# Sampled attention: step selectors with a table of row differences, half of them written as signs by ScalarE

## What was changed

Selectors become steps: an entry says whether the place is at or above the row, as +0.5 or -0.5 (VectorE, first half of a unit) or +1 or -1 (ScalarE's Sign, second half, in four parts; its results are halved when they are copied out). The table holds differences of neighbouring rows, made by one more matmul per batch with the matrix `steps`; its last row is the sum that takes out the halves.

```diff
 # vector
-nc.vector.tensor_scalar(v, v, row_of[0:S2 + 1, :], None, ALU.is_equal).then_inc(s1["hot"], 1)
+nc.vector.tensor_scalar(v, v, row_of[0:S2 + 1, :], 0.5, ALU.is_ge, ALU.subtract).then_inc(s1["hot"], 1)
 chosen(0)
-chosen(1)
 raw_positions(1)
 chosen(2)
-chosen(3)
 ...
     weights(n)
     outputs(n)
-    if 2 * n + 5 < 2 * N_UNITS:
-        chosen(2 * n + 5)
 # scalar
+def signs(n, lo, hi):
+    m_ = 2 * n + 1
+    act.wait_ge(s1[f"in{m_ % 4}"], 16 * (m_ // 4 + 1))
+    width = POINTS * HALF // 4
+    for part in range(lo, hi):
+        v = ring[m_ % 4].rearrange("j r n -> j (r n)")[:, part * width:(part + 1) * width]
+        ins = nc.scalar.activation(v, v, ACT.Sign, bias=half_row[0:S2 + 1, :])
+    if hi == 4:
+        ins.then_inc(s1["signs"], 1)
 ...
+act.wait_ge(s1["steps"], 1)
+signs(0, 0, 4)
 for n in range(N_UNITS):
     b, g = n // 4, n % 4
-    if n:
-        exps(n - 1)
     for t in range(NT):
+        if n and t == 2:
+            exps(n - 1)
         taken(n, t)
+        if n + 1 < N_UNITS and t >= 2:
+            signs(n + 1, *((0, 1) if t == 2 else (1, 4)))
 # taken, for t >= 2: the two copies become three, with a scale
+nc.scalar.activation(keys, src[:, :, :, 0:2 * HD], ACT.Copy, scale=0.5)
+nc.scalar.activation(values[:, 0], of_values[:, 0], ACT.Copy, scale=0.5)
+nc.scalar.activation(values[:, 1], of_values[:, 1], ACT.Copy, scale=0.5).then_inc(s1["out"], 1)
 # table_step, s == 1
+src = arrived("df", b)[0:S2 + 1, :]
+nc.scalar.copy(table[b][:, 0, :, :].rearrange("j h c -> j (h c)"), src).then_inc(s1["tab"], 1)
+nc.scalar.copy(raw_table, src).then_inc(free7_act, 1)
 # tensor
+def differences(b):
+    k7 = take("df", b)
+    pe.wait_ge(s1["rest"], 3 * b + 1)
+    if b == 0:
+        pe.wait_ge(s1["steps"], 1)
+    nc.tensor.matmul(ps[0:S2 + 1, k7, :], steps, raw_table, start=True, stop=True).then_inc(turn7, 1)
 # fetched
-if t % 2 == 0:
-    pe.wait_ge(s1["hot"], m_ + 1)
+if t == 0:
+    pe.wait_ge(s1["hot"], n + 1)
+if t == 2:
+    pe.wait_ge(s1["signs"], n + 1)
 # gpsimd, once, before the first table
+ch.link(nc.gpsimd.tensor_scalar(half_row, row_of[:, :], -1.0, 0.5, ALU.mult, ALU.add))
+ch.link(nc.gpsimd.memset(steps, 0.0))
+for fill, base, step in ((1.0, 0, -1), (-1.0, 1, -1)):
+    ch.link(nc.gpsimd.affine_select(out=steps, in_=steps, compare_op=ALU.not_equal, fill=fill, base=base,
+                                    pattern=[[step, S2 + 1]], channel_multiplier=1))
+nc.gpsimd.affine_select(out=steps, in_=steps, compare_op=ALU.not_equal, fill=1.0, base=-S2,
+                        pattern=[[-2 * S2, S2 + 1]], channel_multiplier=1).then_inc(s1["steps"], 1)
```

More of the change, by code:

```diff
@@ L617, in build @@
         s1 = {n: sem("s1_" + n) for n in ("pad", "from", "fix", "tab", "rest", "kept", "in0", "in1", "in2", "in3",
-                                          "hot", "pv", "out", "shift", "w", "vw", "o")}
+                                          "hot", "signs", "pv", "out", "shift", "steps", "o")}
         k = {n: sem("k_" + n) for n in ("stats", "mean", "rstd", "xn", "turn", "xnT", "sim", "seen", "idx", "dot", "act", "hv", "added")}
@@ L2704, in sampled_attention @@
             se = [carve(NT, POINTS) for _ in range(2)]; sums = [carve(NT * HG) for _ in range(2)]
+            steps = carve(S2 + 1, rows=S2 + 1); half_row = carve(1)
             got = bs0[:, :]
@@ L2726, in sampled_attention @@
             uses = []
-            in_six = [("kv", 0), ("q", 0), ("off", 0), ("ln", 1), ("qt", 1), ("kv", 1), ("off", 2), ("off", 3), ("rt", 1), ("rt", 2), ("lg", 0), ("lg", 1),
+            in_six = [("kv", 0), ("q", 0), ("off", 0), ("df", 0), ("ln", 1), ("qt", 1), ("kv", 1), ("off", 2), ("off", 3), ("rt", 1), ("rt", 2), ("lg", 0), ("lg", 1),
                       ("lg", 2), ("lg", 3), ("pl", 2)] + [("o", b) for b in range(B)] + [("y", b) for b in range(3)]
             bank_of = {(name, b): 6 if (name, b) in in_six else 7
-                       for name in ("kv", "ln", "q", "qt", "off", "low", "rt", "lg", "pl", "o", "y") for b in range(B)}
+                       for name in ("kv", "ln", "q", "qt", "off", "df", "low", "rt", "lg", "pl", "o", "y") for b in range(B)}
             def plan(*key):
@@ L2739, in sampled_attention @@
                 if b == 0:
-                    plan("low", 0)
+                    plan("df", 0); plan("low", 0)
             for b in range(B):
@@ L2749, in sampled_attention @@
                     plan("o", b - 1)
+                if b + 1 < B:
+                    plan("df", b + 1)
                 if b + 2 < B:
@@ L2853, in table_step @@
                         pool.wait_ge(s1["tab"], 3 * b + s)
+                        if s == 1:
+                            pool.wait_ge(free7_act, emptied(place["df", b])[0])
                         nc.gpsimd.tensor_tensor(raw_table, raw_table, table[b][:, s - 1, :, :].rearrange("j h c -> j (h c)"),
@@ L2980, in tensor @@
                     if b == 0:
+                        differences(0)
                         lower(0)
@@ L2993, in tensor @@
                             outputs_turned(b - 1)
+                        if (g, t) == (1, 1) and b + 1 < B:
+                            differences(b + 1)
                         if (g, t) == (1, 2) and b + 2 < B:
@@ L3052, in table_step @@
                         ins.then_inc(free7_act, 1)
+                    elif s == 1:
+                        src = arrived("df", b)[0:S2 + 1, :]
+                        nc.scalar.copy(table[b][:, 0, :, :].rearrange("j h c -> j (h c)"), src).then_inc(s1["tab"], 1)
+                        nc.scalar.copy(raw_table, src).then_inc(free7_act, 1)
                     else:
@@ L3063, in taken @@
                     M = POINTS * 2 * HD
[L3064 to L3068, removed]
+                    keys = gk[n % 2][:, M * t:M * t + M].rearrange("p (k r e) -> p k r e", k=2, r=2 * NK)
+                    values = gv[n % 2][:, M * t:M * t + M].rearrange("p (k e r s) -> p k r e s", k=2, e=HD, s=2)
+                    of_values = src[:, :, :, 2 * HD:4 * HD].rearrange("p k r (e s) -> p k r e s", s=2)
+                    if t < 2:
+                        nc.scalar.copy(keys, src[:, :, :, 0:2 * HD])
+                        nc.scalar.copy(values, of_values).then_inc(s1["out"], 1)
+                    else:
+                        nc.scalar.activation(keys, src[:, :, :, 0:2 * HD], ACT.Copy, scale=0.5)
[10 more added lines that the diff above has]
+                        ins.then_inc(s1["signs"], 1)
                 def exps(n):
```

## What the kernel has to compute

```python
loc_x = jnp.mod(ref + off + loc, sign_lens[:, None, None, None])
xg = loc_x / (key_len - 1) * 2.0 - 1.0
ix = ((xg + 1.0) * key_len - 1.0) / 2.0
x0 = jnp.floor(ix)
dx = ix - x0
i0 = x0.astype(jnp.int32); i1 = i0 + 1
w0 = (1.0 - dx)[..., None]; w1 = dx[..., None]
sk = 0.5 * (w0 * _gather_pad0(Kh, i0) + w1 * _gather_pad0(Kh, i1))
sv = 0.5 * (w0 * _gather_pad0(Vh, i0) + w1 * _gather_pad0(Vh, i1))
scores = jnp.einsum('bhqd,bhqkd->bhqk', Qh / math.sqrt(HD), sk)
attn = jax.nn.softmax(scores, axis=-1)
ctx = jnp.einsum('bhqk,bhqkd->bhqd', attn, sv)
```

## Baseline

| | |
|---|---|
| median of 3 runs | 1663.13 us (1655.1 to 1670.1) |
| profiled execution, its own time | 1674.48 us |
| its span | 1672.0 us |
| busy in the span: TensorE matmuls, VectorE, ScalarE, GpSimd | 1123.6, 1042.1, 524.1, 587.0 us |
| mean granted TensorE clock | 0.784 |
| first and last start of the gather matmuls (line 2953) | 656.0 and 900.6 us |

### One profiled run, no edit

One profiled execution on the slowest core, in us unless ns is written; L12 is line 12 of the kernel. 1 busy time (PEld: TensorE's weight loads), 2 busy tenths in 40 slices (PEclk: granted clock), 3 DMA queues, 4 the chain that ended last, 5 costly groups with the idle time before them and its releaser, 6 DMA issues. The chain is left out here.

```text
span 1672.0 us, 26006 instructions
## 1 busy us (share of the span) xinstructions
PE 1123.6 (67%) x9324; PEld 733.6 (44%) x9324; DVE 1042.1 (62%) x2995; ACT 524.1 (31%) x1045; POOL 587.0 (35%) x680
## 2 busy tenths in 40 slices
PE   1467988787868964556463399788648987856510
PEld 0333434343347963556463288433337943322200
DVE  2455676767643435999999466455434445668896
ACT  0123434443424532222221133144314513423300
POOL 7033323223341551101032544201345521256674
PEclk9978889998879985555555599888958997867665
DMA  4920000000032224444260112230002210022232
GB/s 118 314 69 1 1 1 1 1 1 13 11 101 70 71 77 113 101 113 113 64 153 14 42 58 61 67 110 1 17 27 63 72 59 13 11 79 81 83 102 73
DMA packets 74245, 106.19 MB, mean 64 GB/s; under 512 B 11501, under 2 KB 55712, under 8 KB 71616
## 3 DMA queue, kind: packets, MB, share of 16 engines
q1 hardware_dynamic: 59968, 72.16, 16.0%
q0 software_dynamic: 14144, 32.32, 6.4%
HBM read 77.10 MB, written 27.33 MB: 62 GB/s over the span
## 5 line engine op out<-in xcount | busy, mean ns | idle before, releaser
L856 POOL DMA_INDIRECT y_d<-arena,goal x138 | 132.6, 961 | 174.1 <-DVE arena L939 100.6
L1694 DVE CUSTOM_DVE_ANT_0 arena<-ps,far 128x512 f32<-128x512 f32 (+3 forms) x256 | 116.6, 488 | 64.3 <-PE ps L1379 62.6
L2033 POOL DMA_INDIRECT wide<-in_w_ud,arena x128 | 130.1, 1016 | 75.2 <-DVE arena L2064 38.8
L2953 PE MATMUL ps<-wide,arena 78*128 78x32 bf16 x3840 | 110.6, 187 | 47.7 <-ACT wide L3066 34.1
L2953 PEld LDWEIGHTS ps<-wide,arena 78*128 78x128 bf16 x3840 | 109.4, 104 | 54.3 <-ACT wide L3066 38.0
L1015 PEld LDWEIGHTS ps<-arena 128*128 128x128 f32 (+1 forms) x1012 | 123.3, 191 | 4.1
L1015 PE MATMUL ps<-arena 128*128 128x128 f32 (+1 forms) x1012 | 123.6, 274 | 0.0
L1296 POOL TENSOR_SCALAR_AFFINE_SELECT arena<-arena 128x520 f32<-128x520 f32 (+1 forms) x64 | 41.1, 654 | 154.9 <-ACT arena L1567 154.8
L1567 ACT ACTIVATE arena<-ps 128x1024 f32<-128x1024 f32 x80 | 78.4, 1022 | 50.9 <-PE ps L1400 50.6
L1379 PE MATMUL ps<-fr 32*128 32x256 f32 (+3 forms) x256 | 84.1, 409 | 14.1 <-DVE arena L1694 11.0
L1006 PE MATMUL ps<-arena 128*128 128x256 f32 x368 | 89.7, 387 | 1.6 <-DVE arena L915 1.6
(11 more groups left out here) (514 smaller groups left out, 2570.2 us busy)
## 6 DMA issues: line engine op xcount, KB each, us to landing
arena<-low_d SPq DMA_DIRECT2D x32, 780.0 KB
xs_d<-zrow SPq DMA_DIRECT2D x1, 10320.0 KB, 39.8
arena<-xs_d SPq DMA_DIRECT2D x69, 129.0 KB, 2.1
arena<-y_d SPq DMA_DIRECT2D x16, 256.0 KB, 3.3
arena<-in_w SPq DMA_DIRECT2D x2, 1408.0 KB
y_d<-arena,goal POOLq DMA_INDIRECT x138
wide<-in_Wfc SPq DMA_DIRECT2D x1, 2048.0 KB, 11.9
wide<-in_Wproj SPq DMA_DIRECT2D x8, 256.0 KB, 6.7
```

The lines of the kernel that those rows point to most:

```text
L856: pool.indirect_dma_start(out=y_d, in_=yb[:, i % 2, c, :], in_offset=None, out_offset=bass.IndirectOffsetOnAxis(ap=goal[:, i % 4, c:c + 1] ...
L1694: ins = nc.vector.tensor_tensor_reduce(junk[:, n % 2, 384 * i:384 * i + w], ps[:, n % 2, 384 * i:384 * i + w], far[:, T - w:T], 1.0, 3 * N ...
L2033: pool.indirect_dma_start(out=rows_g[t % 4][:, h, :], out_offset=None, in_=A["w_ud"], in_offset=bass.IndirectOffsetOnAxis(ap=eidi[:, t % 8 ...
L2953: mm = nc.tensor.matmul(ps[:, 2 * (i % 3) + h // 2, col:col + 4 * HD], ring[m_ % 4][:, h * NK + p_, t % 2 * P:t % 2 * P + P], table[n // 4 ...
```

## Expected

The prediction took VectorE to set the pace of the sampled attention. It summed 1663.1 - 24.7 (comparisons removed) + 6 (new waits) - 2 (won at the start) to about 1642 us, with a range of 1631 to 1659 us.

## Measured

Change in run time: -1.4%.

The changed kernel takes 1638.95 us, median of 4 runs (1635.29 to 1643.11); the kernel before took 1661.96 us in the same comparison. The ratio is 0.9861, with a 95% interval of 0.9821 to 0.9900. A second timing of both gave 1637.82 and 1662.16 us, ratio 0.9863 (0.9826 to 0.9900). The forecast was 1642 us.

The account below looks back on a forecast made before the run.

Parts of the forecast that it names:

- The main cause: Sampled attention: VectorE sets the pace, busy 14.11 us of each 15.6 us on average; TensorE has 8.50, ScalarE 3.70.
- 24.7 us removed: Units of sampled attention: 16 of VectorE's 32 comparisons go to ScalarE, 1.546 us each, so 24.7 us off VectorE.
- about 6 lost to new waits: Units of sampled attention: VectorE waits at units with little other work, 4 to 8 us in all, entered as +6.
- 2 won at the start: Start of sampled attention: VectorE no longer stands at the last two arrivals, entered as -2 us.
- ScalarE had the room: Units of sampled attention: ScalarE has some 9.4 us of work per unit against 12.6 us left on VectorE.
- a sign of 1,280 columns at 1.34 us: ScalarE, four per unit: priced from 699 ns at 512 columns plus 0.84 ns per further column; 5.4 us per unit.
- The step that was wrong: Units of sampled attention: 4 to 8 us of VectorE waits, placed at units with little other VectorE work.
- the matmul and copy of the difference table off the path: Once per batch: the difference table costs a matmul and a ScalarE copy, off the path; no time was added.
- The placing of the exponential between the copies: ScalarE, each unit: three signs and two pairs of copies, about 5.5 us, just fit during VectorE's scores and own comparison.
- The other side: Sign and Exp need different tables, two 1.283 us loads per unit; ScalarE sets the pace, about 1672 us; slower: chance 0.09.

## Looking back

### Why the prediction was right

**The main cause.** VectorE sets the pace of the sampled attention (in the kernel before it was busy for 219.2 of the 230.2 us from the first unit's scores to the last unit's), and the change takes 16 of its 32 comparisons of about 1.55 us away. In what follows, the stage runs from GpSimd's first sum of this attention to the last unit's reciprocal; its start ends, and its units begin, at the first unit's scores. VectorE's work fell by 24.7 us in the whole kernel (1042.1 to 1017.4 us), the stage by 20.8 us (295.1 to 274.3), and the time by 23.0 us (1661.96 to 1638.95 us). With the new form of selectors and table but all comparisons still on VectorE, the kernel took 1662.53 us, a ratio of 1.0013 to the kernel before, and the stage 295.1 us as before: the form alone is worth nothing, only the move counts.

**The sum.** The forecast was 24.7 us removed, about 6 lost to new waits and 2 won at the start, so 1642 us. In the trace, 14 of the comparisons lie between the first and the last unit's scores (21.6 us at 1.546 us each) and two before. The units became 15.9 us shorter, so 5.7 us were lost there; the start became 4.9 us shorter, 1.8 us more than its two comparisons, since VectorE no longer waits in turn for the second halves to arrive (its waits for places fell by 6.6 us there, of which 3.6 came back as waits for TensorE). 24.7 - 5.7 + 1.8 is 20.8 us. The 2.2 us by which the medians differ more than the stage lie within the interval of the ratio (0.9821 to 0.9900, so 17 to 30 us). The sizes of the terms were right; that 6 met 5.7 is luck in part, since 3.9 of it are a single wait that the forecast had not foreseen.

**ScalarE had the room.** The forecast priced a sign of 1,280 columns at 1.34 us from two other activations; it took 1.37 us, and four in a row 5.12 us. Between the first and last scores ScalarE then had 136 us of work in 214 us. When half of the signs were written twice, its work there grew by 35.6 us and the units by 9.0 us. When instead the second comparison was left out and given to nobody, the kernel took 1641.72 us, no less than the changed one, and VectorE had 11.0 us without work in the units against 16.3 us in the changed kernel. These 5 us come from the order of ScalarE's work and not from the signs: with the exponential put ahead of the unit's copies and every sign kept, VectorE had 11.2 us without work. So next to nothing of the 84 us of signs reached VectorE.

**The step that was wrong: where the waits fall.** The forecast spread 4 to 8 us of waits over units with little other VectorE work, and called the matmul and copy of the difference table off the path. The place was wrong. Of 5.4 us of waits for the exponential, 3.9 are one wait, at the first unit. There ScalarE did three signs, the copies of two steps, a wait for the matmul of differences with its two copies (2.1 us), and the load of the exponential's table (1.28 us) before the exponential. With the first exponential alone put ahead of those, the units took 210.4 us instead of 214.3; with the two difference copies alone put behind it, 212.0 us. So the difference table was on the path, once. The other three waits, 1.5 us in all, lie in later units, as the forecast had it. The placing of the exponential between the copies, which the forecast took to fit just so, was not needed: with all exponentials first, VectorE's own comparison covers them, the load included; VectorE waited 0.3 us for exponentials, and the units took 210.0 us. Whether these 4 us reach the end is not shown: two timings of that kernel gave 1631.06 and 1642.53 us, against 1638.95 and 1637.82 us for the changed one.

**The other side did not come.** The forecast's case for a slower kernel was that Sign and Exp need different tables, with two loads of 1.283 us in every unit. In the whole stage the trace has one load of 1.283 us, at the exponential's line, before the change and after it; the 64 signs and 16 exponentials in turn need no other. The Trainium skill, page "ScalarE: Activation LUTs", section "Table sets: the hidden batching unit", says that cheap functions stand in every set beside one expensive one. It doesn't list Sign in the sets that it shows; the single load agrees with Sign being one of the cheap ones. The forecast's price of a sign held as well. The Trainium skill, page "ScalarE: Activation LUTs", section "What ACT_TABLE_LOAD costs", gives about 0.83 ns per column and 280 ns for an activation with a bias per partition, which would make the sign 1.35 us, an estimate from that page; the trace has 1.37 us.

**How much more there is.** In this order of work the road is nearly at its end. With the exponential first and the other half's comparison left out too, VectorE's work in the units fell by 22.6 us, but the units by 12.6 us, to 197.4 us; VectorE began to wait for ScalarE (13.2 us, 2.3 with that comparison in place). With a quarter more of the comparisons really on ScalarE, the kernel took 1640.37 us, and the units 212.9 us instead of 210.0: VectorE's 9.8 us came back as 13.3 us of waits for ScalarE's last copies. ScalarE waited 37.7 us for VectorE's scores in that kernel, so another order of its work might give more; none was tried.

### What to carry to other kernels

When one engine is busy through a stage and another has a quarter of its load, an instruction that can be written in the other's terms can be moved even at three times its price: 1.55 us per unit off VectorE for 5.1 us on ScalarE gave 21 of 25 us. Look at the first pass of the loop by itself, since one-off work (a table load, a first copy) meets the new order there. When you ask for more, look at the order in which the receiver works and not at its busy share. Where the whole kernel varies by 10 to 20 us from execution to execution, time the stage between two of its own instructions.

### What was not expected of the hardware

The stage repeats within 0.4 us between profiles of the same kernel (274.3 and 274.6; 270.6 and 270.2 us), while the part ahead of it took from 613.2 to 622.5 us, and the last attention's exponentials from 461.4 to 477.7 us from the first to the last, in kernels that don't differ there. Most of the spread of the time lies there; what makes it is open.

VectorE's subtraction of the maxima, 0.24 us in most units, took 2.35 us in one, and GpSimd was running then:

```profile
752.98 1.15 POOL L2859 TENSOR_TENSOR ws<-ws,wide 78x512 f32<-78x512 f32 x1 [0.73 <-ACT wide L3083]
753.09 2.35 DVE L3218 TENSOR_TENSOR arena<-arena 128x80 f32<-128x80 f32 x1
754.09 1.26 POOL L2848 TENSOR_TENSOR x_all<-x_all,bo 128x512 f32<-128x512 f32 x1
```

It ends 0.1 us after the second of GpSimd's two sums (755.44 and 755.35 us). It is not alone. In the units of the changed kernel five VectorE instructions took over 0.6 us longer than the median of their line, 5.0 us together. All five are operations of one tile with another (TENSOR_TENSOR) that began while a GpSimd sum ran, and each ended 0.1 to 0.2 us after that sum, or after the next where a second followed; a reduction of a single tile, begun at 718.84 us with 1.1 us of such a sum still to run, took its usual 1.49 us. So some of VectorE's busy time is standing still beside GpSimd. What moving those sums would give was not tested.
